# A mixture-of-experts stage on one core: expert weights split on chip into two fp32r parts, in place of plain fp32 matmuls

### What is the reference?

```python
def _L1_ffn_ref(x, gate_w, expert_w, expert_b):
    logits = xf @ gate_w.T
    w, idx = jax.lax.top_k(logits, TOP_K)
    w = jax.nn.softmax(w, axis=-1)
    combine = jnp.zeros((T, NUM_EXPERTS)).at[jnp.arange(T)[:, None], idx].add(w)
    def body(acc, params):
        W, b, c = params
        return (acc + c[:, None] * (xf @ W.T + b), None)
    out, _ = jax.lax.scan(body, jnp.zeros_like(xf), (expert_w, expert_b, combine.T))
x = x + jnp.tanh(g_ffn[1]) * _L1_ffn_ref(_layernorm(x, axis=-1), ...)
```

### What does the change do?

The transposed tokens and each expert's weights are split on chip: ScalarE writes the upper part as fp32r, VectorE the rest (value minus upper part), the weights in two halves. TensorE multiplies with three fp32r matmuls per chunk. The copy of the result moves from VectorE to ScalarE. The bias matmuls and their adds come ahead of the slots. The slots are written out instead of looped, so GpSimd reads the indices in place; a gather now skips the empty places of a slot. The weights have nine buffers, and a buffer is loaded again once it is split. Below is the diff, cut to its core.

```diff
-        RING = 8
+        RING = 9
...
-            taken = sb("taken", [P, RING, E], ctx=ctx)
-            takenT = sb("takenT", [P, LANES, KC, P], ctx=ctx)
+            taken = sb("taken", [P, TAKEN, E], ctx=ctx)
+
+
+            def turned_hi(k):
+                return xT_hi[:, :, (k % TAKEN) * P:(k % TAKEN + 1) * P]
+
+            def turned_lo(k):
+                return xT_lo[:, :, (k % TAKEN) * P:(k % TAKEN + 1) * P]
+
+            def expert_hi(k):
+                return cT_hi[:, :, (k % 2) * E:(k % 2 + 1) * E]
+
+            def expert_lo(k):
+                return cT_lo[:, :, (k % 2) * E:(k % 2 + 1) * E]
...
-                    def weights(r, k, expert):
-                        wait(sp, e_mm, r, RING, k - RING + 1)
-                        sp.dma_start(expert_weights(k), a["ew"][bass.ds(expert, 1)].rearrange("o p c n -> p (o c) n")).then_inc(w_in[k], 16)
-
...
+                    def weights(k, expert):
+                        after(sp, w_lo_s, 2 * (k - RING + 1))
...
+                        sp.dma_start(expert_weights(k), src).then_inc(w_in[k % RING], 16)
+
...
-                    STATIC = NX // RING
-                    with sp.Fori(1, STATIC) as r:
-                        for k in range(RING):
-                            weights(r, k, r * RING + k)
+                    for k in range(RING, NX):
+                        weights(k, k)
...
                 def _(pool):
                     nc.gpsimd.memset(ones_raw, 1.0).then_inc(constants, 1)
-                    nc.gpsimd.memset(zero[:, :], 0.0).then_inc(constants, 1)
-                    pool.wait_ge(constants, 2)
+                    nc.gpsimd.memset(taken[:, 0:4, :], 0.0).then_inc(blank, 1)
+                    nc.gpsimd.memset(taken[:, 4:6, P:], 0.0).then_inc(blank, 1)
+                    nc.gpsimd.memset(taken[:, 6:8, (4 + NB) * NX:], 0.0).then_inc(blank, 1)
+                    pool.wait_ge(blank, 3)
                     pool.wait_ge(rows_out, 32)
                     pool.wait_ge(tokens_ready, 1)
...
-                    def carry(n):
-
-                        nc.gpsimd.tensor_tensor(gatepost[:, n:n + 1], zero[:, :], zero[:, :], ALU.add)
-
-                    def take(r, k):
-
-                        lane = k % RING
-                        wait(pool, t_turned, r, RING, k - RING + 1)
-                        carry(0)
-                        nc.gpsimd.tensor_copy(take_at[:, lane:lane + 1], place_token[:, bass.ds(r * RING + k, 1)]).then_inc(take_set, 1)
-                        wait(pool, take_set, r, RING, k + 1)
-                        carry(1)
+                    def take(k):
+
+                        lane = k % TAKEN
+                        after(pool, t_turned, k - TAKEN + 1)
                         pool.indirect_dma_start(out=taken[:, lane, :], out_offset=None, in_=xn_rows,
-                                                in_offset=bass.IndirectOffsetOnAxis(ap=take_at[:, lane:lane + 1].bitcast(U32), axis=0)).then_inc(t_in[lane], 16)
-
-                    def give(r, k):
+                                                in_offset=bass.IndirectOffsetOnAxis(ap=place_token[:, k:k + 1].bitcast(U32), axis=0),
+                                                bounds_check=T - 1, oob_is_err=False).then_inc(t_in[lane], 16)
+
+                    def give(k):
 
                         lane = k % LANES
-                        wait(pool, e_kept, r, RING, k + 1)
-                        carry(0)
-                        nc.gpsimd.tensor_copy(give_at[:, lane:lane + 1], place_row[:, bass.ds(r * RING + k, 1)]).then_inc(give_set, 1)
-                        wait(pool, give_set, r, RING, k + 1)
-                        carry(1)
-                        pool.indirect_dma_start(out=picked, out_offset=bass.IndirectOffsetOnAxis(ap=give_at[:, lane:lane + 1].bitcast(U32), axis=0),
+                        pool.wait_ge(e_kept, k + 1)
+                        pool.indirect_dma_start(out=picked, out_offset=bass.IndirectOffsetOnAxis(ap=place_row[:, k:k + 1].bitcast(U32), axis=0),
                                                 in_=result[:, lane, :], in_offset=None, bounds_check=TOP * T - 1, oob_is_err=False).then_inc(y_out[lane], 16)
...
-                    def keep_turned(r, k):
-                        wait(act, t_turned, r, RING, k + 1)
-                        wait(act, e_mm, r, RING, k - LANES + 1)
-                        nc.scalar.activation(takenT[:, k % LANES, :, :], psum[k % 2][:, :].rearrange("p (c t) -> p c t", c=KC), ACT.Copy).then_inc(t_kept, 1)
...
+                    def turned_upper(k):
+                        act.wait_ge(t_turned, k + 1)
+                        after(act, e_mm, k - TAKEN + 1)
+                        nc.scalar.activation(turned_hi(k), psum[k % 2][:, :].rearrange("p (c t) -> p c t", c=KC), ACT.Copy).then_inc(t_hi, 1)
+
+                    def expert_upper(k, half):
+
+                        if half == 0:
+                            act.wait_ge(w_in[k % RING], 16 + 16 * (k // RING))
+                            after(act, e_half, k - 1)
+                        else:
+                            after(act, e_mm, k - 1)
+                        rows = slice(2 * half, 2 * half + 2)
+                        nc.scalar.activation(expert_hi(k)[:, rows, :], expert_weights(k)[:, rows, :], ACT.Copy).then_inc(w_hi_s, 1)
+
+                    def keep_result(k):
+                        lane = k % LANES
+                        act.wait_ge(e_mm, k + 1)
+                        after(act, y_out[lane], 16 * (k // LANES))
+                        nc.scalar.activation(result[:, lane, :], psum[4 + lane][:, :], ACT.Copy).then_inc(e_kept, 1)
+
+                    def one(k, end):
+                        if k + 1 < end:
+                            expert_upper(k + 1, 0)
+                            turned_upper(k + 1)
+                            expert_upper(k + 1, 1)
+                        keep_result(k)
+
+                    expert_upper(0, 0)
+                    expert_upper(0, 1)
+                    turned_upper(0)
+                    for k in range(ALWAYS):
+                        one(k, ALWAYS)
...
-                    nc.vector.tensor_scalar(place_token[:, :], place_row[:, :], T - 1, None, ALU.bitwise_and).then_inc(tokens_ready, 1)
+                    nc.vector.tensor_scalar(place_token[:, :], place_row[:, :], NOWHERE | (T - 1), None, ALU.bitwise_and).then_inc(tokens_ready, 1)
...
-                    def keep_result(r, k):
-                        lane = k % LANES
-                        wait(dve, e_mm, r, RING, k + 1)
-                        wait(dve, y_out[lane], r, LANE_ROUND, 16 * lane_turn(k))
-                        nc.vector.tensor_copy(result[:, lane, :], psum[4 + lane][:, :]).then_inc(e_kept, 1)
...
+                    def turned_rest(k):
+                        dve.wait_ge(t_hi, k + 1)
+                        nc.vector.tensor_tensor(turned_lo(k), psum[k % 2][:, :].rearrange("p (c t) -> p c t", c=KC),
+                                                turned_hi(k).bitcast(F32), ALU.subtract).then_inc(t_lo, 1)
+
+                    def expert_rest(k, half):
+                        dve.wait_ge(w_hi_s, 2 * k + half + 1)
+                        rows = slice(2 * half, 2 * half + 2)
+                        nc.vector.tensor_tensor(expert_lo(k)[:, rows, :], expert_weights(k)[:, rows, :],
+                                                expert_hi(k)[:, rows, :].bitcast(F32), ALU.subtract).then_inc(w_lo_s, 1)
+
+                    def add_bias(t):
                         dve.wait_ge(m_bmm, t + 1)
                         nc.vector.tensor_tensor(x[:, t, :], psum[2 + t % 2][:, :], x[:, t, :], ALU.add).then_inc(m_badd, 1)
...
+                    def one(k, end):
+                        if k + 1 < end:
+                            expert_rest(k + 1, 0)
+                            turned_rest(k + 1)
+                            expert_rest(k + 1, 1)
+
+                    expert_rest(0, 0)
+                    expert_rest(0, 1)
+                    for t in TILES:
+                        add_bias(t)
+                    turned_rest(0)
+                    for k in range(ALWAYS):
+                        one(k, ALWAYS)
+                        if k == 1:
+                            owners()
...
-                    def turn(r, k):
-                        lane = k % RING
-                        wait(pe, t_in[lane], r, 16, 16 + 16 * (k // RING))
-                        wait(pe, t_kept, r, RING, k - 1)
+                    def turn(k):
+                        lane = k % TAKEN
+                        pe.wait_ge(t_in[lane], 16 + 16 * (k // TAKEN))
+                        after(pe, t_lo, k - 1)
                         for c in range(KC):
                             mm = nc.tensor.transpose(psum[k % 2][:, c * P:(c + 1) * P], taken[:, lane, c * P:(c + 1) * P], ident[:, :])
                         mm.then_inc(t_turned, 1)
 
-                    def multiply(r, k):
+                    def multiply(k):
```

(173 more changed lines are left out.)

2 lines of the change are left out of this document (1 added, 1 removed).

### What did one profiled run look like?

The page is one execution under the profiler, slowest core; times in us unless marked ns, Lnnn a source line. Parts: engine busy times, 40 slices in busy tenths (PEclk is TensorE's granted clock), DMA queues, the critical chain, the costliest instruction groups (busy, mean ns, idle before and its releaser), DMA issues. The chain is left out here.

```text
span 966.6 us, 14114 instructions
## 1 busy us (share of the span) xinstructions
PE 878.0 (91%) x4754; PEld 698.0 (72%) x4754; DVE 586.5 (61%) x1235; ACT 320.0 (33%) x883; POOL 436.1 (45%) x543
## 2 busy tenths in 40 slices
PE   2899999999999999999999999878998639999993
PEld 1788989989889888889889888656785324445440
DVE  5867767757757757757757758555835671112126
ACT  3344235235236236235235334443134201111100
POOL 6538318418417417417417424153200027777740
PEclk9999999999999999999999999997998758999995
DMA  8102102001101101101101100061001168999906
GB/s 348 68 1 67 44 1 73 38 0 57 52 0 47 61 0 43 65 0 43 65 0 43 43 1 2 0 254 70 0 1 44 64 272 275 368 370 367 344 32 262
DMA packets 22851, 93.91 MB, mean 97 GB/s; under 512 B 5112, under 2 KB 5624, under 8 KB 15008
## 3 DMA queue, kind: packets, MB, share of 16 engines
q1 hardware_dynamic: 16672, 78.77, 21.6%
q0 software_dynamic: 6144, 14.70, 4.4%
HBM read 85.05 MB, written 13.63 MB: 102 GB/s over the span
## 5 line engine op out<-in xcount | busy, mean ns | idle before, releaser
L409 POOL TENSOR_TENSOR qT<-straight,turned 128x512 f32<-128x512 f32 x64 | 82.6, 1290 | 238.9 <-DVE turned L518 238.9
L121 PE MATMUL bank<-xT_hi,wq_hi 128*128 128x256 f32 x512 | 149.0, 291 | 0.1
L123 PE MATMUL bank<-xT_hi,wq_lo 128*128 128x256 f32 x512 | 144.4, 282 | 0.0
L122 PE MATMUL bank<-xT_lo,wq_hi 128*128 128x256 f32 x512 | 144.3, 282 | 0.0
L453 ACT ACTIVATE probs<-filled,negmax 128x128 f32<-128x128 f32 x256 | 99.7, 391 | 126.8 <-DVE negmax L530 126.8
L518 DVE TENSOR_TENSOR turned<-bank,sinT 64x512 f32<-64x512 f32 x160 | 110.2, 689 | 2.2
L121 PE MATMUL bank<-wo_hi,oT_hi 128*128 128x512 f32 x256 | 102.3, 400 | 5.3 <-DVE oT_lo L542 4.2
L123 PE MATMUL bank<-wo_hi,oT_lo 128*128 128x512 f32 x256 | 100.1, 391 | 0.0
L122 PE MATMUL bank<-wo_lo,oT_hi 128*128 128x512 f32 x256 | 99.9, 390 | 0.0
L1440 DVE COPY loaded<-bank 128x512 f32<-128x512 f32 x36 | 24.9, 691 | 120.4 <-PE bank L1493 117.2
L121 PEld LDWEIGHTS bank<-xT_hi,wq_hi 128*128 128x128 f32 x512 | 96.8, 189 | 0.7 <-POOL wq_lo L146 0.3
(11 more groups left out here) (216 smaller groups left out, 1860.9 us busy)
## 6 DMA issues: line engine op xcount, KB each, us to landing
late_w<-in_ew SPq DMA_DIRECT2D x26, 1024.0 KB, 8.1
early_w<-in_ew SPq DMA_DIRECT2D x10, 1024.0 KB
raw_big<-in_wq SPq DMA_DIRECT2D x8, 1024.0 KB
raw_big<-in_wo SPq DMA_DIRECT2D x8, 1024.0 KB
late_w<-picked SPq DMA_DIRECT2D x8, 512.0 KB, 7.2
x<-in_x SPq DMA_DIRECT2D x2, 1024.0 KB
raw_k<-in_wk SPq DMA_DIRECT2D x8, 256.0 KB
raw_v<-in_wv SPq DMA_DIRECT2D x8, 256.0 KB
```

The costliest lines, as they stand in the source:

```text
L121: nc.tensor.matmul(out_, hi, r_hi, start=start, stop=False)
L122: nc.tensor.matmul(out_, hi, r_lo, start=False, stop=False)
L123: return nc.tensor.matmul(out_, lo, r_hi, start=False, stop=stop)
L409: nc.gpsimd.tensor_tensor(dst, shaped(straight[:, k, :], key), shaped(turned[:, k, :], key), ALU.add).then_inc(rope_sum, 1)
```

### How fast was the old version?

| what | value |
|---|---|
| time, median of 3 runs | 965.65 us (965.25 to 968.12) |
| span of the profiled execution | 966.6 us |
| TensorE / weight loads / VectorE / ScalarE / GpSimd busy | 91% / 72% / 61% / 33% / 45% |
| first transpose of slot 0 starts, in the timeline | 794.83 us |
| first multiply of slot 0 starts, in the chain of waits | 798.26 us |
| last slot's matmuls end, bias matmuls start, in the chain | 939.31 us |
| first read-back of results issued, in the timeline | 945.24 us |
| last adds (L1459) start, in the chain | 951.44 us |
| DMA busy and rate, 840 to 880 us | 0.96, 366 GB/s |
| granted clock of TensorE, 760 to 800 / 840 to 920 us | 0.54 / 1.00 |

### What did the forecast say?

The prediction took TensorE to bound the slots before, with DMA close behind, and ScalarE after the change. Slots save 13 us, the tail 4, front and owner arithmetic lose 5: 12 us saved, 954 us, range 944 to 965.

### Did it help?

The edit hardly moved the run time (-0.43%).

| kernel | median | runs |
|---|---|---|
| before | 966.37 us (965.25 to 971.28) | 20 |
| changed | 962.87 us (959.95 to 967.78) | 20 |
| ratio | 0.9957, 95% interval 0.9942 to 0.9972 | |

The change makes the kernel 0.4% faster, about 4 us. The two profiled executions have spans of 966.6 and 959.8 us, 6.8 apart. The changed kernel's profiled run took 961.64 us, 1.8 more than its span and 1.2 less than the median. With the same 1.8 us the profiled run of before took about 968.4 (an estimate), 2.0 above its median. So some 3 of the 6.8 us are the choice of the two runs; what follows places the 6.8.

The account below looks back on a forecast made before the run.

Parts of the forecast that it names:

- the owner arithmetic: Inside slot 1: arithmetic predicted to add 2 us.
- A slot at 3.5 us, 13 us saved over 36 slots: In the 36 slots: ScalarE sets 3.5 us a slot in place of 3.87, saving 13 us.
- the loop: Slots: result copy, splits of slot k+2, then its matmuls; 3.9 us plus 2.8 for two slots, 3.4 a slot.
- DMA kept from becoming the next limit by the skipped rows: In the slots: DMA loses the rows of empty places, off the path, which keeps it from becoming the next limit.
- The bias work in front costs 3 us: Ahead of the slots: 3 us lost, partly inside the first gather's wait, partly at a clock low anyway.
- The tail saves 4 us: After the slots: bias matmuls disappear, read-back lands some 2 us after issue, last adds begin after 8 us instead of 12.
- The way to the other side: In the slots: splits slowed by each other and DMA, loop at 4.1 us a slot, 975 us; slower given chance 0.09.
- The products themselves: TensorE in each slot: twelve fp32r matmuls 0.23 us apart, 2.8 us, replace four fp32 chunks of 0.86 us each.

### Why was the prediction right in direction and wrong in size?

The forecast was 954 us, 12 less than before, with a range of 944 to 965. The measured 962.87 us is inside the range and on the forecast side, but the gain is a third of the forecast one. **The main cause of the outcome:** the three fp32r products shorten a slot from 3.87 to 3.26 us, and put back to plain fp32 alone the kernel took 975.2 us instead of 962.9. But two other things give back most of it. The bias matmuls, moved ahead of the slots, run at half clock and delay slot 0 by 8.2 us: with them behind the slots again the kernel took 957.4 us. And the scatters take up to 13 us beside the weight loads, more than four result buffers can cover at the shorter slot, which costs 5.3 us: with eight buffers it took 958.2 us.

In the three parts of the span the two traces give -13.7 + 9.1 - 2.1 = -6.7 us, some 3 of them by the choice of the two runs. The forecast had -11 (13 saved, 2 lost to the owner arithmetic), + 3 and - 4, that is -12. So the miss lies ahead of the slots, 6 us, and behind them, 2 us. The slots themselves gave nearly 3 us more than forecast, and that by luck, as two errors there stood against each other.

- **A slot at 3.5 us, 13 us saved over 36 slots.** The size was near: 121.4 us over 35 steps is 3.47 each, the owner arithmetic included; without its 2 us the slots saved 15.7. The reason was wrong. The prediction had ScalarE set the slot, with 3.45 us of work in a row, and close behind it the loop from a result through its copy and the splits to the matmuls two slots later, 3.4. Where nothing disturbs, TensorE sets it, at 3.26 us: it had no gap in 36 us of the trace, so that neither ScalarE nor the loop can have needed more. ScalarE's four operations overlap at their ends. The timeline of the changed kernel (start, duration) shows each one starting before the one ahead of it is over:

```profile
835.28 1.05 ACT L1298 ACTIVATE cT_hi<-late_w 128x1024 fp32r<-128x1024 f32 x1
836.23 0.59 ACT L1288 ACTIVATE xT_hi<-bank 128x512 fp32r<-128x512 f32 x1
836.70 1.06 ACT L1298 ACTIVATE cT_hi<-late_w 128x1024 fp32r<-128x1024 f32 x1
838.11 0.60 ACT L1304 ACTIVATE loaded<-bank 128x512 f32<-128x512 f32 x1 [0.34 <-issue]
```

  From start to start they cost 0.95, 0.47 and, for the copy of the result, 0.50 us (838.11 to the next split at 838.61, in the same timeline). The gap of 0.34 ahead of that copy is slack, so ScalarE has about 3.0 us of work in a slot (0.95 + 0.47 + 1.07 + 0.50). What brought the mean back up to 3.47 are the waits for scatters (3.65 instead of 3.26 us a step in slots 14 to 28, 5.3 us by the run with eight result buffers) and the owner arithmetic.
- **DMA kept from becoming the next limit by the skipped rows.** This step failed. GpSimd's queue did fall from 13.65 to 8.41 MB in this stage, but the slots got shorter too, and DMA stayed 0.98 busy from 826 to 862 us and 0.93 from there to 911. A scatter then takes 13.03 us from issue to completion; with DMA nearly idle it takes 3.18. The round of a buffer is longer by the copy and the issue: from the copy at 864.88 us to the next copy into the same buffer at 879.39 are 14.5 us. Four buffers leave 4 x 3.26 = 13.0 us for it, where the kernel before left 4 x 3.87 = 15.5 and its result copies never waited for a scatter:

```profile
L1440 DVE COPY loaded<-bank 128x512 f32<-128x512 f32 x36 | 24.9, 691 | 120.4 <-PE bank L1493 117.2
```

  In the changed kernel ScalarE waits 7.1 us for scatters, and since the next split stands behind that copy on ScalarE, TensorE runs dry. The timeline of the changed kernel shows one such case:

```profile
872.16 0.60 ACT L1304 ACTIVATE loaded<-bank 128x512 f32<-128x512 f32 x1 [0.22 <-DMA picked<-loaded,place_row]
...
876.19 0.60 ACT L1304 ACTIVATE loaded<-bank 128x512 f32<-128x512 f32 x1 [1.04 <-DMA picked<-loaded,place_row]
...
876.69 1.05 ACT L1298 ACTIVATE cT_hi<-late_w 128x1024 fp32r<-128x1024 f32 x1
...
879.65 0.50 PE L121 MATMUL bank<-cT_hi,xT_hi 128*128 128x512 f32 x1 [0.58 <-DVE xT_lo L1439]
```

  A copy that waits 1.04 us for a scatter puts off the next split (876.69), and three microseconds later TensorE waits 0.58 us for the split tokens. With half the weight bytes, and also with eight result buffers and all the bytes, TensorE had no gap in the same stretch, and the kernel took 956.2 and 958.2 us. The Trainium skill, "DMA: Bandwidth & Descriptors", "Queues, rings and completion order", states that each DMA engine takes turns between the queues it has work for, packet by packet; a scatter on GpSimd's queue beside full weight loads on another would then get only its turns. The latencies of 3.18 and 13.03 us agree with that, but no run here shows the order of the packets.
- **The bias work in front costs 3 us.** This step failed most, and it is the largest mis-sized term: 8.2 us by the run with the bias matmuls put back behind the slots (slot 0's result was copied 18.9 us after the 48-column matmuls that stand ahead of the changed part, instead of 27.1). The prediction rightly let part of it hide in the wait for the gathers, which in that run lasts to 801.5 us. It also held that the clock would be low in that time anyway. It stays low much longer: in the kernel before it rose at about 803 us, 5 us after slot 0's matmuls began; in the changed kernel the granted clock is 0.50 up to 811 us, with TensorE busy since 792.4 but for 0.6 us. From 792.4 to 806.4 it ran nothing but matmuls with 32 rows of operand. With the rows padded to 128 by zeros the clock was at 1.00 from 798 us on, all but 2 us of the delay vanished in the wait for the gathers (20.9 us from the same matmuls to slot 0's copy), and the kernel took 957.3 us. The kernel before already had the hint: there the bias matmuls behind the slots began at full clock, and after 944 us the granted clock was 0.50 with TensorE busy all the time. Four stretches of the kernel before show both, the rise in slot 0 and the fall (window, its length, busy us of TensorE first, granted clock third from the end):

```profile
802.00:804.00 2.00, 2.00 (x4) 0.69 (x3) 0.00 (x0) 0.00 (x0) 1.61 (x6) 0.70 0.54 143
804.00:806.00 2.00, 2.00 (x9) 1.20 (x8) 0.69 (x1) 0.60 (x1) 1.76 (x5) 1.00 0.73 176
...
940.00:942.00 2.00, 2.00 (x5) 0.48 (x3) 1.43 (x3) 0.00 (x0) 1.28 (x4) 1.00 0.00 0
...
944.00:946.00 2.00, 2.00 (x4) 0.82 (x3) 0.69 (x1) 0.00 (x0) 0.00 (x0) 0.50 0.00 0
```

  The Trainium skill, "TensorE: Matmul & The Clock Gate", "What's actually happening", states that the clock gate opens with activity and ties its two states to how busy TensorE has been. By busy time alone the clock would have risen inside the 14 us of bias work, as it rose 5 us into slot 0 in the kernel before; the trace differs (0.50 throughout), and the measurement decides.
- **Splitting ahead of slot 0.** It was not priced, and costs little: with the bias work behind again, slot 0's result is copied 0.8 us later than before, counted from the 48-column matmuls (18.9 against 18.1). The gather of slot 1, which stands ahead of slot 0's matmuls in both kernels, took 6.94 us there instead of 3.62; why was not tested.
- **The owner arithmetic in slot 1 costs 2 us.** Right in size, and read from the trace alone: slot 3 comes 5.23 us after slot 2, 1.97 more than the usual step. With plain fp32 products, where TensorE waits for no subtraction, that step was 3.87 like the others.
- **The tail saves 4 us.** It saves 2.1 by the two traces, and 1.9 by the run with the bias work behind. The adds begin 9.0 us after the last result copy, in place of 12.1 before and 8 forecast: the read-back, issued from 940.11 us on, lands its first piece after 3.4 us and not 2. Then the 16 adds take 12.4 us in place of 11.7, with two waits of 0.24 us for later pieces, of which the last was issued at 943.62 and took 10.81 to land.
- **The way to the other side,** splits slowed by each other and by the DMA traffic, did not come: 1.06 and 1.22 us, against 1.06 and the 1.23 estimated.

The products themselves cost what was forecast: a slot's twelve fp32r matmuls start 0.23 us apart. The Trainium skill, "FP8 and Floating Point Precision", "TensorE Precision Notes", states that true fp32 takes four passes through the array. The trace agrees nearly: 0.86 us a chunk against 0.23 for one fp32r matmul, 3.7 times. So three products take 2.8 us a slot against 3.44.

### What carries over to other kernels?

When a stage gets shorter, multiply the buffers of every ring by the new period, and compare that with the longest latency in the trace, not the usual one, plus the copy and the issue ahead of it: four buffers had room for a scatter of 13 us at 3.87 us a slot and not at 3.26. Before work is moved into a wait, price it at the clock that it will itself bring about; matmuls with few rows kept TensorE at half speed here, and padding them with zeros gave back 5 us. And take a change apart by undoing its largest piece alone: here one piece won 12 us and the others lost 8. No run has both the padding and the eight buffers, so what the two give together is not shown. And when two traces are compared, count from a mark ahead of the changed part: it lay up to 4 us apart here.

### What was not expected of the hardware?

- TensorE, busy without a gap from 792.4 to 806.4 us with matmuls of 32 rows x 512 columns in fp32, stayed at a granted clock of 0.50 (1.2 GHz). The same matmuls with 128 rows, 96 of them zeros, brought it to 1.00 (2.4 GHz) by 798 us.
- A scatter of one slot's rows took 3.18 us with DMA almost idle and 13.0 to 13.2 us between 1 MB loads, in a stretch in which DMA was 0.93 busy.
- ScalarE's operations overlap by about 0.1 us each: 1024 columns take 1.05 us, but the next operation starts 0.95 us after the start.
